# Five relays of a four-layer graph network: tiles normalised on GpSimd, float32 chunks transposed, parts split straight from PSUM

## The chip, the cores and the metric

One core of a Trainium2 chip runs one program for the whole network. The metric is the device time of one execution in microseconds (us), the median of several runs. A profile of one execution shows the five engines (TensorE, VectorE, ScalarE, GpSimd, SyncE) and the DMA queues; in its rows they are PE (its weight loads PEld), DVE, ACT, POOL and SP.

## The reference

Four layers work on x (2048 rows of 256 float32) and a symmetric adjacency matrix of 2048 x 2048. Each layer normalises x, clips it at zero, and adds its result to x.

```python
h = jnp.maximum(_layernorm(x, axis=-1), 0.0)
x = x + _L0_gnn_ref(h, adj, W)        # Wh = h @ W.T; softmax over neighbours of Wh @ Wh.T / (norms * norms.T + 1e-8); @ Wh
h = jnp.maximum(_layernorm(x, axis=-1), 0.0)
x = x + _L1_gnn_ref(h, adj, ...)      # leaky(mean of the first 64 neighbours @ W_nb.T + b_nb) + leaky(h @ W_line.T + b_line)
h = jnp.maximum(_layernorm(x, axis=-1), 0.0)
x = x + _L2_gnn_ref(adj, h, W, attn)  # hh = h @ W; softmax of leaky(s1_i + s2_j) over neighbours @ hh; elu
h = jnp.maximum(_layernorm(x, axis=-1), 0.0)
x = x + _L3_gnn_ref(h, adj, WQ, WK, WV, we, be)
# 8 heads: attn = softmax(Q K^T * scaling + energy, neighbours only); hard = (attn == row maximum) / 8; out = hard @ V
```

## The kernel before

The program runs ten stages, with a barrier of all engines between two of them (`stage_end`): load and mask preparation; **front 0**; the unit rows of layer 0; layer 0's attention; **front 1**; layer 1's sums; **front 2**; layer 2's attention; **front 3**; layer 3's hard attention. Within a stage each engine has its own list of instructions, written out by hand, and waits on semaphores.

A front (class `Front`) normalises x, transposes it and applies the layer's weights. x lies in SBUF as 16 row tiles of 128 x 256; four tiles make a chunk of 512 rows. Products keep float32 accuracy with two float16 parts of each operand, high and low, and three products: high-high, high-low, low-high (`TERMS`, `product`). That makes 24 matmuls for one output of a chunk.

The relay of one chunk g: VectorE has the row scales (`r2`, `nbias`) from the statistics (`bn_stats`, `bn_aggr`, a square root on ScalarE and three small steps). Then ScalarE writes four normalised and clipped tiles to `h32` (`relu`, L370). VectorE splits the chunk into `hn`: high (L348), then low (L350). TensorE transposes both, 16 blocks of float16 (L401), into two PSUM banks. ScalarE copies all of it to `hT` (L377), which has two buffers. TensorE multiplies (L424, `linear_rows`) into four banks; ScalarE copies these out as float32 (`post_act`: L458, L722, L724, L1282, L1287, L1292); VectorE splits the copy into the float16 parts that the layer's own stage reads (`post_dve`). `linear_rows` of chunk g waits until ScalarE has emptied the four banks of chunk g-1.

Front 0 has 256 output columns, front 1 has 512, front 2 has 258. Front 3 makes keys, queries and values (three times 24 matmuls a chunk: keys and queries with 512 moving columns, values with 256). Its keys and queries are saved to DRAM by SP (`save`, L1328) and gathered back (`rows_of_heads`, L1320) so that each head has its four product parts on 128 partitions: `k4` and `q4`.

The unit rows: `l0_unit_vector` scales the 16 tiles of Wh by the inverse of their norm and splits them; TensorE makes 16 float32 products that spread a column over a row (L509), then transposes 64 blocks (L520).

The hard attention (`l3_tensor`, `l3_vector`, `l3_scalar`) takes 16 row tiles; in each, for 8 heads, VectorE scans two halves of 1024 keys (L1464). `SLOTS` sets the order of the 16 scans of a tile: head by head, the second half one head behind the first. ScalarE makes the sign of each head's distances (`sign`, L1499), once both halves are scanned, and the mask of the next tile after head 5 (`mask`, L1512). The first scan of head h needs the sign of head h-4, whose buffer it takes. SP gathers the last key chunk and the queries of heads 4 to 7 in this stage (`l3_sync`), and TensorE waits for them at head 4 of tile 0.

## Time and profile before

| what | value |
|---|---|
| median of 3 runs | 1145.48 us (1144.25 to 1146.86) |
| the profiled execution's own time | 1146.21 us |
| its span in the profile | 1144.4 us |
| mean granted TensorE clock | 0.894 |
| busy: PE, DVE, ACT, POOL | 882.4, 868.7, 731.7, 123.8 us |

The span is what the profiler saw between the first and the last instruction; the execution's time has some 1.8 us around it. Busy time says how full an engine was, not what the others waited for.

### The profile page before, as it was taken

To read this page: it belongs to the slowest core of one execution; us is meant where nothing else is said; L and a number is where in the kernel's file an instruction comes from. 1 tells how busy PE (TensorE), PEld (TensorE's weight loads), DVE (VectorE), ACT (ScalarE), POOL (GpSimd) and SP (SyncE) were. 2 spreads that over 40 slices of the span, in tenths; PEclk is the share of its full clock that TensorE was granted. 3 is DMA by queue.
4 is the path that set the end of the run, shared out by engine and by line. 5 is a ranking of instruction groups with operands and counts; after the bars stand their busy time and mean duration, and the time that the engine had idled before them with its cause. 6 is when DMAs were issued, how large, how long until landed. Compare 5 with 4: busy or idle time off the path is not lost.

```text
span 1144.4 us, 22860 instructions
## 1 busy us (share of the span) xinstructions
PE 882.4 (77%) x8512; PEld 596.8 (52%) x8512; DVE 868.7 (76%) x1617; ACT 731.7 (64%) x834; POOL 123.8 (11%) x202
## 2 busy tenths in 40 slices
PE   2545699999578985529899875737889889889986
PEld 1535466666345664414555453404666666656665
DVE  3978578888644577578797576649999999999993
ACT  3973666666460101616677676439889889898883
POOL 1000000000006882001111000000001000000101
PEclk9568799999888998857999897958999999999999
DMA  9900000000000000000000001980000000000000
GB/s 346 387 1 1 1 1 2 1 0 1 10 1 1 1 1 1 1 0 1 1 1 1 1 2 55 279 190 1 11 11 18 9 9 9 18 9 9 10 20 11
DMA packets 25762, 40.98 MB, mean 36 GB/s; under 512 B 2401, under 2 KB 23137, under 8 KB 23649
## 3 DMA queue, kind: packets, MB, share of 16 engines
q1 hardware_dynamic: 21104, 35.92, 9.6%
q10 hardware_dynamic: 4592, 4.20, 1.1%
q8 instruction: 40, 0.66, 0.2%
q14 instruction: 26, 0.20, 0.1%
HBM read 31.72 MB, written 8.39 MB: 35 GB/s over the span
## 4 chain that ended last, share of the span: by engine, by line
issue 34%; PE 20%; DVE 7%; ACT 4%; POOL 2%; DMA 1%; SPq 1%; POOLq 0%; ACTq 0%; DVEq 0%
PE psum L424 3%; PE psum L815 2%; PE psum L813 2%; PE psum L1068 2%; PE psum L1069 2%; PE psum L1070 2%; PE psum L1054 1%; PE psum L1058 1%; DVE arena L1182 1%; PE psum L794 1%; PE psum L801 1%; POOL arena L1538 1%; PE psum L1056 1%; DVE arena L1195 1%; DMA qk_rows<-arena 1%
## 5 line engine op out<-in xcount | busy, mean ns | idle before, releaser
L1499 ACT ACTIVATE arena<-arena,row_min 128x2048 fp8e4<-128x2048 f32 x128 | 253.4, 1995 | 42.4 <-DVE row_min L1464 41.2
L1402 PE MATMUL psum<-arena 128*128 128x512 f16 x512 | 153.3, 407 | 65.4 <-DVE row_min L1464 42.5
L1464 DVE CUSTOM_DVE_ANT_0 arena<-psum,arena 128x1024 f32<-128x1024 f32 x128 | 155.9, 1219 | 15.3 <-PE psum L1402 13.5
L1464 DVE CUSTOM_DVE_ANT_0 arena<-psum,arena,row_min 128x1024 f32<-128x1024 f32 x128 | 163.6, 1279 | 2.0 <-PE psum L1402 1.1
L1415 PE MATMUL psum<-head_bit,arena 128*128 128x128 bf16 x2048 | 126.1, 220 | 3.1 <-issue 3.0
L1415 PEld LDWEIGHTS psum<-head_bit,arena 128*128 128x128 fp8e4 x2048 | 117.7, 98 | 19.5 <-issue 15.9
L1425 PEld LDWEIGHTS psum<-arena 128*128 128x128 fp8e4 x2048 | 80.2, 101 | 42.6 <-issue 34.8
L598 PE MATMUL psum<-arena 128*128 128x512 f16 (+1 forms) x384 | 95.8, 388 | 4.2 <-POOLq L140 4.2
L1402 PEld LDWEIGHTS psum<-arena 128*128 (+1 forms) x512 | 39.1, 100 | 106.7 <-issue 55.3
L1425 PE MATMUL psum<-arena 128*128 128x64 f16 x2048 | 86.5, 198 | 5.5 <-DVE arena L1473 4.5
L424 PE MATMUL psum<-arena 128*128 128x256 f16 (+2 forms) x480 | 78.5, 322 | 12.6 <-ACT arena L724 4.8
L1068 PE MATMUL psum<-arena 128*128 128x257 f16 x256 | 72.5, 283 | 7.8 <-ACT arena L1102 6.6
L401 PE MATMUL psum<-ident,arena 128*128 128x128 f16 x256 | 23.1, 263 | 68.0 <-DVE arena L350 67.9
L637 ACT ACTIVATE arena<-arena 128x512 f32<-128x512 f32 x64 | 40.3, 629 | 52.5 <-DVE arena L692 52.5
L1069 PE MATMUL psum<-arena 128*128 128x257 f16 x256 | 73.2, 286 | 0.0
L1070 PE MATMUL psum<-arena 128*128 128x257 f16 x256 | 72.4, 283 | 0.0
L572 PE MATMUL psum<-arena 128*128 128x257 f16 x256 | 69.8, 273 | 1.6 <-DVE arena L682 1.4
L1473 DVE TENSOR_SCALAR arena<-arena 128x1024 uint16<-128x1024 uint16 x128 | 54.0, 423 | 21.5 <-ACT arena L1505 16.8
L573 PE MATMUL psum<-arena 128*128 128x257 f16 x256 | 70.3, 275 | 0.0
L849 DVE SCALAR_TENSOR_TENSOR arena<-psum,arena 128x512 bf16<-128x512 f32 x64 | 45.1, 746 | 32.5 <-PE psum L794 32.5
L574 PE MATMUL psum<-arena 128*128 128x257 f16 x256 | 69.4, 271 | 0.0
L424 PEld LDWEIGHTS psum<-arena 128*128 128x128 f16 x480 | 46.6, 100 | 42.0 <-issue 8.9
(227 smaller groups left out, 1743.3 us busy)
## 6 DMA issues: line engine op xcount, KB each, us to landing
arena<-adj SPq DMA_DIRECT2D x16, 1024.0 KB, 8.1
arena<-qk_rows SPq DMA_DIRECT2D x48, 128.0 KB, 3.3
qk_rows<-arena SPq DMA_DIRECT2D x16, 256.0 KB, 4.0
arena<-x ACTq DMA_DIRECT2D x1, 2048.0 KB, 27.2
x_save<-arena SPq DMA_DIRECT2D x1, 2048.0 KB, 8.6
arena<-qk_rows SPq DMA_DIRECT2D x4, 512.0 KB, 9.6
arena<-x_save SPq DMA_DIRECT2D x16, 128.0 KB, 2.0
out<-arena SPq DMA_DIRECT2D x16, 128.0 KB, 1.7
```

What stands on the lines that cost most here:

```text
L424: last = pe.matmul(dst, lhs(a, k), rhs(b, k), start=(n == 0), stop=(n == len(TERMS) * K - 1))
L572: pe.matmul(o, e[:, 0, P * t:P * t + P], G[:, j, 0, 0:D + 1], start=(j == 0), stop=False)
L573: pe.matmul(o, e[:, 0, P * t:P * t + P], G[:, j, 1, 0:D + 1], start=False, stop=False)
L598: last = pe.matmul(dst, WhnT[:, a, k, P * j:P * j + P], WhnT[:, b, k, bass.ds(c * CH, CH)], start=(m == 1), stop=(m == 3 * K))
L1068: pe.matmul(o, e[:, 0, P * t:P * t + P], G[:, j, 0, 0:D + 1], start=(j == 0), stop=False)
L1069: pe.matmul(o, e[:, 0, P * t:P * t + P], G[:, j, 1, 0:D + 1], start=False, stop=False)
L1070: last = pe.matmul(o, e[:, 1, P * t:P * t + P], G[:, j, 0, 0:D + 1], start=False, stop=(j == T - 1))
L1402: last = pe.matmul(psum[:, 2 * buf + c, :], q4[:, h, bass.ds(n * P, P)], k4[:, h, HB * q + CH * c:HB * q + CH * c + CH], start=True, stop= ...
L1415: last = pe.matmul(psum[:, 6, c:c + P], picks[1 - par][:, h, P * j:P * j + P], head_bit[:, h], start=(h == 0), stop=(h == H - 1))
L1425: last = pe.matmul(psum[:, 7, 64 * h:64 * h + 64], hb[h % 2].bitcast(F8)[:, P * j:P * j + P], G[:, j, :, DH * h:DH * h + DH], start=(j == ...
L1464: dve.tensor_tensor_reduce(ms[h % 4][:, q], psum[:, 2 * buf:2 * buf + 2, :].rearrange("p a b -> p (a b)"), m3[par][:, HB * q:HB * q + HB], ...
L1499: act.activation(picks[par][:, h].rearrange("p (a b) -> p a b", a=2), ms[h % 4], ACT.Sign, bias=row_min[:, 1, h:h + 1], scale=-1.0, satura ...
```

## The change

- Fronts: statistics are aggregated row by row where they are made, and ScalarE's table for the square root is loaded at the end of the stage before (`sqrt_table`). GpSimd makes the normalised tiles, unclipped, except the first two, which ScalarE makes. TensorE transposes the float32 tiles, 8 blocks a chunk. ScalarE clips and rounds the transposed chunk from PSUM (`high`), VectorE takes the low part from PSUM (`low`). `hT` has four buffers. TensorE waits for the low part only at its first use.
- Hand-overs: the linear layer signals each half of a chunk; ScalarE copies halves from PSUM straight to their float16 high part, and VectorE makes the low part from PSUM. Banks are freed by halves. In front 3 keys, queries and values take two pairs of banks in turn.
- Unit rows: GpSimd scales the tiles, TensorE transposes them as float32, and its 16 spreading products come last; the low parts of Wh are made here.
- Front 1: GpSimd restores the diagonal behind its tiles.
- SP in front 3: x is saved first; a chunk's keys are gathered only after the next chunk's are saved; half of the gathers' number, twice the size. Queries beyond the first chunk, and the last keys of heads 4 to 7, are gathered in the hard attention's stage, which waits for them itself. Its tile 0 takes the scans in another order (`SLOTS_0`).

The core of the diff:

```diff
-        hn = [at(A_F + 8192 + 4096 * b, [2, TC, D], F16) for b in range(2)]
-        hT = [at(A_F + 16384 + 4096 * b, [2, K, CH], F16) for b in range(2)]
+        hT = [at(A_F + 8192 + 4096 * g, [2, K, CH], F16) for g in range(4)]
...
+            if isinstance(i, int):
+                row_aggregate(dve, front, i)
+
+        def row_aggregate(dve, front, i):
+
+            dve.wait_ge(front.stats, i + 1)
+            dve.bn_aggr(mv[:, i], st6[:, i]).then_inc(front.aggr, 1)
+
+        def sqrt_table(act):
+
+            act.activation(tiny[:, 10:11], ones32[:, 0:1], ACT.Sqrt)
...
+                def low(g):
+                    dve.wait_ge(self.hi_ok, g + 1)
+                    dve.scalar_tensor_tensor(hT[g][:, 1], tp32(g % 2), 0.0, hT[g][:, 0], ALU.max, ALU.subtract
+                                             ).then_inc(self.lo_ok, 1)
...
+            def pool(self, pool):
+                pool.wait_ge(self.stats, T + 4)
+                for g in range(C):
                     if g >= 2:
...
+                        pool.wait_ge(self.turned, g - 1)
+                    for t in range(2 if g == 0 else 0, TC):
+                        i = TC * g + t
+                        nc.gpsimd.tensor_scalar(h32[g % 2][:, t], xs[:, i], r2[:, i:i + 1], nbias[:, i:i + 1],
+                                                ALU.mult, ALU.add).then_inc(self.h_ok, 1)
...
+                for t in range(2):
+                    act.activation(h32[0][:, t], xs[:, t], ACT.Identity, scale=r2[:, t:t + 1], bias=nbias[:, t:t + 1]
+                                   ).then_inc(self.h_act, 1)
+
+                def high(g):
                     act.wait_ge(self.turned, g + 1)
...
+                    act.activation(hT[g][:, 0], tp32(g % 2), ACT.Relu).then_inc(self.hi_ok, 1)
...
+                            last = pe.transpose(tp32(g % 2)[:, k, P * t:P * t + P], h32[g % 2][:, t, P * k:P * k + P],
+                                                ident32[:])
...
+                if low and (b if rows_right else a) == 1:
+                    pe.wait_ge(*low)
...
+                    dve.scalar_tensor_tensor(G[:, r:r + 2, 1, 0:D], psum[:, bank:bank + 2, 0:D], G_DOWN,
+                                             G[:, r:r + 2, 0, 0:D], ALU.mult, ALU.subtract).then_inc(f.post_v, 1)
...
+                    nc.gpsimd.tensor_scalar(whn32[g % 2][:, t], gf[:, i], ucol[:, i:i + 1], 1.0, ALU.mult, ALU.mult
+                                            ).then_inc(l0b_v, 1)
...
+        SLOTS_0 = ([(h, 0) for h in range(4)] + [(0, 1), (1, 1)]
+                   + [s for h in range(2, 6) for s in ((h + 2, 0), (h, 1))] + [(6, 1), (7, 1)])
...
+                        if isinstance(n, int) and n == 0:
+                            act.wait_ge(q_saved, 16 * K * C)
...
+        def restore_pool(pool):
+            nc.gpsimd.tensor_scalar(diag_blocks, diag_save, NEG, 0.0, ALU.mult, ALU.add).then_inc(dg, 1)
```

TensorE's row in front 0, before (L401 turns float16 parts, L424 is the linear layer):

```order
L401 MATMUL psum<-ident,arena 128x128 x32
L424 MATMUL psum<-arena 128x256 x24
L401 MATMUL psum<-ident,arena 128x128 x16
L424 MATMUL psum<-arena 128x256 x24
L401 MATMUL psum<-ident,arena 128x128 x16
L424 MATMUL psum<-arena 128x256 x48
```

And now, in the same place (L409 turns float32 tiles, L430 is the linear layer):

```order
L409 MATMUL psum<-ident,arena 128x128 x16
L430 MATMUL psum<-arena 128x256 x24
L409 MATMUL psum<-ident,arena 128x128 x8
L430 MATMUL psum<-arena 128x256 x24
L409 MATMUL psum<-ident,arena 128x128 x8
L430 MATMUL psum<-arena 128x256 x48
```

The order of chunks is the same; each transposes half as many blocks, in float32.

ScalarE's row in front 0, before (L362 the root, L370 the normalised tiles, L377 the turned chunk, L458 the result):

```order
L362 ACT_TABLE_LOAD
L362 ACTIVATE cols<-cols 128x16
L370 ACTIVATE arena<-arena,cols 128x256 x8
L377 ACTIVATE arena<-psum 128x2048
L370 ACTIVATE arena<-arena,cols 128x256 x4
L377 ACTIVATE arena<-psum 128x2048
L458 ACTIVATE arena<-psum 128x1024
L370 ACTIVATE arena<-arena,cols 128x256 x4
L377 ACTIVATE arena<-psum 128x2048
L458 ACTIVATE arena<-psum 128x1024
```

And now (L330 closes the stage before; L381 the root, L384 two tiles, L389 the high part, L468 and L469 the result's halves in float32 and as high part):

```order
L330 ACT_TABLE_LOAD
L330 ACTIVATE tiny<-ones 128x1
L381 ACTIVATE cols<-cols 128x16
L384 ACTIVATE arena<-arena,cols 128x256 x2
L389 ACTIVATE arena<-psum 128x1024 x2
L468 ACTIVATE arena<-psum 128x512
L469 ACTIVATE arena<-psum 128x2x256
L468 ACTIVATE arena<-psum 128x512
L469 ACTIVATE arena<-psum 128x2x256
L389 ACTIVATE arena<-psum 128x1024
```

The table load has moved ahead of the barrier, 14 of 16 tiles are gone from this engine, and the result leaves in halves.

SP's row in front 3 and the start of the hard attention, before (L1328 saves, L1320 gathers, L1344 saves x):

```order
L1328 DMA qk_rows<-arena 128x2x512 x4
L1320 DMA arena<-qk_rows 32x4x512 x12
L1344 DMA x_save<-arena 128x16x256
L1328 DMA qk_rows<-arena 128x2x512 x4
L1320 DMA arena<-qk_rows 32x4x512 x12
L1328 DMA qk_rows<-arena 128x2x512 x4
L1320 DMA arena<-qk_rows 32x4x512 x12
L1328 DMA qk_rows<-arena 128x2x512 x4
L1320 DMA arena<-qk_rows 32x4x512 x8
L1320 DMA arena<-qk_rows 32x4x2048 x4
L1320 DMA arena<-qk_rows 32x4x512 x4
L1557 DMA arena<-x_save 128x256 x2
```

And now (L1369 saves, L1361 gathers, L1376 saves x):

```order
L1376 DMA x_save<-arena 128x16x256
L1369 DMA qk_rows<-arena 128x2x512 x6
L1361 DMA arena<-qk_rows 32x8x512 x4
L1361 DMA arena<-qk_rows 32x4x512 x4
L1369 DMA qk_rows<-arena 128x2x512 x4
L1361 DMA arena<-qk_rows 32x8x512 x4
L1369 DMA qk_rows<-arena 128x2x512 x4
L1361 DMA arena<-qk_rows 32x8x512 x4
L1361 DMA arena<-qk_rows 32x4x512 x4
L1369 DMA qk_rows<-arena 128x2x512 x2
L1361 DMA arena<-qk_rows 32x4x512 x8
L1361 DMA arena<-qk_rows 32x8x1536 x4
```

The saves of a chunk's keys have moved ahead of the gathers of the chunk before it, x is saved first, gathers have become fewer and larger, and most queries come last, as four gathers of 1536 rows.

## Rows read from the trace of the kernel before

**Rows 1.** Engines' busy time (instructions) in the stretch of front 3.

```profile
690.00:732.00 42.00, 30.53 (x215) 19.32 (x216) 24.73 (x44) 26.16 (x31) 0.00 (x0) 0.87 0.50 155
```

**Rows 2.** Timeline of front 0: start us, us, engine, line, operation.

```profile
64.77 5.33 DVE L316 BATCH_NORM_STATS2 st<-arena 128x6 f32<-128x256 f32 x16
70.30 1.17 DVE L334 BATCH_NORM_AGGREGATE mv<-st 128x2 f32<-128x6 f32 x16 [0.21 <-POOLq L140]
73.80 0.18 DVE L342 SCALAR_TENSOR_TENSOR cols<-mv,cols 128x16 f32<-128x16 f32 x1
...
78.21 3.77 PE L401 MATMUL psum<-ident,arena 128*128 128x128 f16 x32 [12.07 <-DVE arena L350]
82.05 3.12 PE L424 MATMUL psum<-arena 128*128 128x256 f16 x24
...
105.59 0.08 DVE L471 DVE_READ_ACCUMULATOR2_ANT cols<- 128x1 f32 x1
```

**Rows 3.** Timeline of front 1.

```profile
307.61 0.43 DVE L316 BATCH_NORM_STATS2 st<-arena 128x6 f32<-128x256 f32 x1
...
312.97 0.17 DVE L342 SCALAR_TENSOR_TENSOR cols<-mv,cols 128x16 f32<-128x16 f32 x1
...
344.10 5.34 PE L424 MATMUL psum<-arena 128*128 128x512 f16 x24 [2.21 <-ACT arena L724]
...
351.26 1.23 DVE L738 TENSOR_TENSOR arena<-arena 128x1024 f16<-128x1024 f32 x1
```

**Rows 4.** Timeline of front 2.

```profile
460.55 0.17 DVE L342 SCALAR_TENSOR_TENSOR cols<-mv,cols 128x16 f32<-128x16 f32 x1
...
487.32 1.22 DVE L738 TENSOR_TENSOR arena<-arena 128x1024 f16<-128x1024 f32 x1
```

**Rows 5.** Timeline of front 3.

```profile
693.26 0.17 DVE L342 SCALAR_TENSOR_TENSOR cols<-mv,cols 128x16 f32<-128x16 f32 x1
...
735.34 1.23 DVE L1307 TENSOR_TENSOR arena<-arena 128x1024 f16<-128x1024 f32 x1
...
743.53 2.56 SPq L1328 DMA_DIRECT2D qk_rows<-arena  x4
```

**Rows 6.** The last save in the chain; and the page's DMA issues.

```profile
744.00 4.25 DMA qk_rows<-arena
...
arena<-qk_rows SPq DMA_DIRECT2D x4, 512.0 KB, 9.6
```

**Rows 7.** Timeline of the hard attention's tile 0 and the next one's first scan.

```profile
750.62 2.00 ACT L1512 ACTIVATE arena<-arena,sc 128x2048 f32<-128x2048 uint8 x1 [9.72 <-DVE sc L1486]
...
753.91 1.22 DVE L1464 CUSTOM_DVE_ANT_0 arena<-psum,arena 128x1024 f32<-128x1024 f32 x1 [3.41 <-PE psum L1402]
...
769.34 1.22 DVE L1464 CUSTOM_DVE_ANT_0 arena<-psum,arena 128x1024 f32<-128x1024 f32 x1 [7.16 <-PE psum L1402]
...
780.78 1.23 DVE L1464 CUSTOM_DVE_ANT_0 arena<-psum,arena 128x1024 f32<-128x1024 f32 x1 [0.75 <-ACT arena L1512]
```

**Rows 8.** Groups by line and form: busy us, mean ns of one, idle before.

```profile
L938 POOL TENSOR_SCALAR arena<-arena 128x256 f32<-128x256 f32 x16 | 8.6, 537 | 1.3
L937 POOL TENSOR_SCALAR arena<-arena 128x256 f32<-128x256 f32 x16 | 17.2, 1076 | 1.4
L849 DVE SCALAR_TENSOR_TENSOR arena<-psum,arena 128x512 bf16<-128x512 f32 x64 | 45.1, 746 | 32.5 <-PE psum L794 32.5
L1117 ACT ACTIVATE arena<-psum 128x512 f32<-128x512 f32 x64 | 38.0, 594 | 38.4 <-PE psum L1058 38.3
L509 PE MATMUL psum<-ident,cols 128*128 128x128 f32 x32 | 5.8, 365 | 8.0 <-DVE cols L487 8.0
```

**Rows 9.** Windows, TensorE alone: busy (instructions), granted clock, DMA.

```profile
700.40:701.20 0.80, 0.69 (x10) 0.90 0.00 0
```

**Rows 10.** Timeline, the unit rows' last step.

```profile
125.76 2.06 ACT L535 ACTIVATE arena<-psum 128x512 f32<-128x512 f32 x4
```

**Rows 11.** One VectorE line of layer 1: ns min/median/max.

```profile
L878 DVE SCALAR_TENSOR_TENSOR arena<-arena x4: 1224/1225/1627, 407.5 to 453.2; 128x1024 f32<-128x1024 f32 x4
```

More of the change, by code:

```diff
@@ L373, in turn @@
[L373 to L383 removed]
+                act.wait_ge(self.stats, T + 4)
@@ L386, in scalar @@
-                turn(2)
+                high(2)
                 self.post_act(act, 1)
-                turn(3)
+                high(3)
                 self.post_act(act, 2)
@@ L699, in l0_vector @@
             l0_chunks(dve, chunk)
+            for t in range((C - 2) * TC):
+                row_aggregate(dve, fronts[1], t)
             for part in range(3 * TC + 1):
@@ L1267, in l3_linear @@
+        def l3_linear(pe, f, g):
+            pe.wait_ge(f.hi_ok, g + 1)
+            for which, w, out in ((0, wsk, k_lin), (1, wsq, q_lin)):
+                l3_pair_free(pe, g, which)
                 for d in range(K):
-                    last = product(pe, psum[:, bank + d, :], lambda hl, k: w[:, hl, k, P * d:P * d + P],
-                                   lambda hl, k: hT[g % 2][:, hl, k])
-                last.then_inc(out, 1)
-            pe.wait_ge(f.post_a, 3 * g + 2)
+                    product(pe, psum[:, l3_pair(g, which) + d, :], lambda hl, k: w[:, hl, k, P * d:P * d + P],
+                            lambda hl, k: hT[g][:, hl, k], (f.lo_ok, g + 1), rows_right=True).then_inc(out, 1)
+            l3_pair_free(pe, g, 2)
@@ L1345, in l3_lay_sync, with chunk @@
-            save(sp, 1, k_c, C - 1, k_saved)
-            save(sp, 0, q_c, C - 1, q_saved)
+            def chunk(g):
+                return slice(CH * g, CH * g + CH)
+            sp.dma_start(x_save, xs).then_inc(xs_ld, 16)
+            save(sp, 1, k_c, 0, k_saved)
+            save(sp, 0, q_c, 0, q_saved)
+            save(sp, 1, k_c, 1, k_saved_odd)
+            sp.wait_ge(k_saved, 16 * K)
+            for r in range(4):
+                rows_of_heads(sp, k4, 1, 0, H, r, r % 2, chunk(0), k_early)
@@ new lines, in l3_lay_sync @@
+            sp.wait_ge(q_saved, 16 * K)
+            for r in range(4):
+                rows_of_heads(sp, q4, 0, 0, H // 2, r, r // 2, chunk(0), q_ld[0])
+            save(sp, 0, q_c, 1, q_saved)
+            save(sp, 1, k_c, 2, k_saved)
+            sp.wait_ge(k_saved_odd, 16 * K)
+            for r in range(4):
+                rows_of_heads(sp, k4, 1, 0, H, r, r % 2, chunk(1), k_early)
+            save(sp, 0, q_c, 2, q_saved)
+            save(sp, 1, k_c, 3, k_saved_odd)
+            sp.wait_ge(k_saved, 16 * K * 2)
@@ L1347, in l3_lay_sync @@
+            for r in range(4):
+                rows_of_heads(sp, k4, 1, 0, H, r, r % 2, chunk(2), k_early)
+            sp.wait_ge(k_saved_odd, 16 * K * 2)
+            for r in range(4):
+                rows_of_heads(sp, k4, 1, 0, H // 2, r, r % 2, chunk(3), k_late[0])
+            save(sp, 0, q_c, 3, q_saved)
             sp.wait_ge(xs_ld, 16)
-            sp.wait_ge(k_saved, 16 * K * C)
-            for r in range(4):
-                rows_of_heads(sp, k4, 1, 0, 4, r, r % 2, slice(CH * (C - 1), N), k_ld[0])
```

386 lines of the change are left out of this document (182 added, 204 removed).

## The prediction

> **What bounds the kernel now.** I read the stretches by engine first. In the front of layer 3 [rows 1] no engine is full: TensorE is busy for 30.5 of 42 us, VectorE for 24.7, ScalarE for 26.2, GpSimd for nothing. It is a relay, so I read the timeline next. In front 0 [rows 2] the row scales are ready at S = 73.98 (start and length of the last small VectorE step); the first float16 transpose starts at 78.21, and the first matmul of the linear layer at 82.05, which is S + 8.07. Then each chunk's 24 matmuls wait for ScalarE and VectorE again, and VectorE ends at 105.67. Fronts 1 to 3 repeat the pattern [rows 3 to 5]. In front 3 the queue is late too: VectorE has split the last keys at 736.57, but SP issues their save only at 743.53, behind twelve gathers; the save then takes 4.25 us to land, and only then come the last gathers [rows 5, 6]. In the hard attention VectorE stands idle for 7.16 us inside the first row tile, for scores whose keys and queries are still on their way [rows 7]. So the order to read in is: who hands over to whom, and what lies ahead of it in its queue.
>
> **The change part by part.** The sum is made against the profiled execution's own 1146.2 us (span 1144.4 and 1.8 around it), which lies 0.7 above the median.
>
> A, until S. Statistics are aggregated row by row, and ScalarE's table is loaded at the end of the stage before. In front 0, the 16 statistics took 5.33 us, pipelined; now each aggregate waits for its own: 0.43 and a hand-over of 0.02, and 0.07 for the aggregate (1.17 / 16), 0.53 in all, so 8.5: 3.2 more. Off the path go the block of aggregates with its hand-over (1.4) and a table load of 1.28, so that of the 3.88 us between the last statistic and S some 1.4 remain: 2.5 less. Net 0.7 lost. In front 1 the gap was 308.04 to 313.14, 5.1 us, with the restored diagonal in it, which goes to GpSimd behind its tiles; now 1.4, and 0.8 for four serial rows: 2.9 gained. The restored diagonal is hidden, since GpSimd has over 15 us left in that front; without that cover its price is up to some 9 us (eight times the dearer row of 128x256 in [rows 8]). Front 2 had no table load: 1.2 gained, 0.9 lost to eight serial rows, 0.3. Front 3 is front 0's gap with 0.8 lost: 1.7. A is 4.2.
>
> B, from S to the first matmul. Now GpSimd normalises (six tiles before the first linear layer, two more on ScalarE), TensorE turns each float32 tile as it comes, ScalarE takes the high part, and VectorE the low part beside it. The price of a tile is bounded by [rows 8]: mult and add with immediates 0.41 (plus 0.09 between), max and mult 1.07. Ours is mult and add with two column scalars; I take 0.6, near the row with the same operations. A float32 transpose is bounded below by a float16 one, 3.77 / 32 = 0.12 at half clock [rows 2], and above by the float32 product of the same shape, 5.8 us for 16 of them, 0.36 [rows 8]; I take 0.24, and 0.12 at full clock, the middle, as neither row has this form. So the first matmul starts at 6 x 0.6, two transposes 0.5, hand-over and pipe 0.4: S + 4.5 instead of 8.07. Four fronts gain 3.6 each, 14.4. The clock takes some of it back. Front 0's first linear layer took 3.12 where a full-speed one takes 2.65 and 0.14 of pipe; in front 3, where the first product comes at 701.5, the clock stood at 0.90 before it, over 700.4 to 701.2, three us after the first transpose [rows 9]. Now the transposes are thin and the linear layer earlier, so about 2.2 us of it lie at half speed: 1.1 lost in each. B is 10.0.
>
> Here a rule of the Trainium skill (TensorE: Matmul & The Clock Gate, Part 4: PE-mode transpose) speaks against the change: transposes do not count as busy for the clock. By that rule, the clock would start to rise only with the linear layer. The trace of this kernel does not agree (0.90 during transposes).
>
> C, from the first matmul to the stage's end. With halves handed over from PSUM, float16 parts made beside each other, and four hT buffers, only TensorE's own work should remain: 24 matmuls of 256 columns take 2.65 (0.11 each), of 512 columns 5.27 (5.34 in [rows 3], less the pipe). Turning the last two chunks is 0.96 each; a tail follows: two ScalarE halves of 0.59 and VectorE's 0.4 to 0.75 [rows 8]. Front 0: 23.6 before, 4 x 2.65 + 1.9 + 1.6 = 14.1 now, 9.5 gained. Front 1: 31.3 before, 4 x 5.27 + 1.9 + 1.9 = 24.9, 6.4 gained. Front 2: 19.7 before (S + 8.07 to 488.54), 14.7 now with half a microsecond of bank waits: 5.0. The work that TensorE covers is 3.1 us a chunk on ScalarE (a whole copy of 0.95, four halves of 0.53) and 2.7 on VectorE, below TensorE's 3.6; were they above, each would add the difference. In front 3 the last keys end it: S + 4.5 + 1.1 + three chunks of 8.0 + 1.9 + 2.65 for the last keys' products + 3.0 for their split = S + 37. SP then is free (its chunk-2 gathers stand behind this save now): two issues 0.9, landing 4.1, four gathers 1.9, the query save 0.9, barrier 0.3: S + 45.1. Before it was 56.9 (693.44 to 750.3, which is 0.3 before ScalarE's first step of the next stage). Of these 11.8 us B has 2.5, so 9.3 are left. C is 30.2. SP's queue now waits for keys of chunk 1 before it gathers chunk 0; queued behind are gathers that nothing needs until the attention.
>
> D, the hard attention. Its first scan began 3.6 us after the stage's start for want of a DMA; now ScalarE's mask ends it (0.3 + 2.0): 1.25 gained. Tile 0 took 26.9 us (753.91 to 780.78) [rows 7]. The new slot order uses the first key halves of four heads first. Less stalls of 7.16 and 0.75, a scan takes 1.18; ScalarE's sign, like its mask, takes 2.0. So ScalarE's sign of head 0 starts after slot 4, delays slot 6 by 0.9, and its mask for tile 1 ends 21.4 after the first scan: 5.5 gained. What is late next are the deferred queries, 3.1 MB, issued 6 us into the stage and needed at 23.7; four gathers of 0.5 MB took 9.6 to land [rows 6], so 15 at that rate, just inside. D is 6.7.
>
> E, the unit rows of layer 0. Before: 105.9 to 127.8, 21.9 us [rows 10]. Now GpSimd can start 0.9 in, shares its time with VectorE's two diagonal steps (2.4), and takes 16 x 0.6 = 9.6; the last transposes 0.5, then 16 float32 products at half clock 6.1, and a copy 0.6: 20.2. If nothing is shared, 17.8. I take 2.5 gained. That GpSimd and VectorE do hold each other up is in [rows 11]: the same VectorE step with two SBUF inputs took 1.22 alone and 1.63 beside GpSimd. In the fronts VectorE reads PSUM and one SBUF tile, as L849 did for 64 times beside a busy GpSimd at 0.746 in the mean [rows 8].
>
> The skill (SBUF — State Buffer) says that a VectorE step with two SBUF inputs and a GpSimd step that reads SBUF exclude each other; both rows agree with it.
>
> F: aggregates inside the attention loops, 28 rows of 0.2, lie beside TensorE, which is busier there; 0 to 2, I take 1 lost.
>
> Sum: 4.2 + 10.0 + 30.2 + 6.7 + 2.5 - 1 = 52.6, so 1093.6 for a profiled run and 1092.9 for the median: 1093.
>
> **The rivals.** (1) GpSimd is slow: 1.15 us a tile, the max-and-mult row. For it: the column scalars may leave the fast form; against it: the operations are those of the 0.41 row. The first matmul comes at S + 7.3, and chunks 2 and 3 wait for tiles: 3.6 lost in fronts 0 and 2, 1.7 in 1 and 3, 16 x 0.55 = 8.8 in the unit rows, 19.4: 1112. (2) The float32 transpose costs the float32 product, 0.36 and 0.2: 2.8 in each front and 1 in the unit rows: 1105. (4) DMA: deferred queries land behind the 1.5 MB issued before them, so tile 1 waits 4 to 6 us: 1098. (5) Slower: one mechanism, GpSimd as the bound of all five relays. Beyond 1.15 us each further 0.1 us a tile costs 14 tiles in four fronts and 16 in the unit rows, 7 us; the 33 us that rival 1 leaves are gone at 1.6 us a tile, and at 1.7 the kernel takes 1150. For it: GpSimd's longest instruction of this shape took 1.45, once VectorE was busy; against it: the mean was 0.54.
>
> The skill (GPSIMD Engine Reference, 3. Performance versus the Vector engine) calls GpSimd the wrong choice for elementwise work, about twice as slow as VectorE. At twice VectorE's time a tile would be near the 0.6 assumed here, so by that rule the sum hardly moves.
>
> **How the numbers follow.** My forecast has 0.50, rival 1 0.15, rival 2 0.17, rival 3 0.06, rival 4 0.07, rival 5 0.05. The low end: cheap transposes (1.1 a front), an early clock (1 a front), nothing shared in the unit rows (1.6): 10 less, 1083. The high end takes in rivals 1 to 4: 1113. Changes of 0.2% (2.3 us) are about what a measurement of this kernel can tell. Of the six cases five are faster by far more: faster 0.94, same 0.01, slower 0.05.
>
> **What would show it.** A: no table load between the aggregates and S. B: the first linear matmul at S + 4.5, tiles on GpSimd at 0.6 apart, transposes at 0.24 and 0.12. C: TensorE without gaps over 0.5 us from there; fronts of about 20, 31 and 20 us from S, and the hard attention's stage 45 us after the last S. D: no DMA wait in tile 0, and tile 1's first scan bound by ScalarE's mask. E: unit rows of 18 to 20 us. It would be wrong if tiles came over 1 us apart, if TensorE waited for low parts, or if the time between the last keys and the stage's end stayed above 12 us.

## The result, and the profile after

The changed kernel took 1088.46 us in the median of 4 executions (1084.36 to 1098.84), the kernel before 1145.38 beside it: a ratio of 0.951 (95% interval 0.946 to 0.956), 56 to 57 us less, where 1093 and a range of 1083 to 1113 were forecast. The execution that was profiled is the slowest of the four, 1098.84 us. Medians and ranges here are of all executions; one of the experiment "lag" (1094.96 us) fell in a slower state and is left out of its ratio.

```profile
span 1097.1 us, 22528 instructions
```

Front 0 (answers to [rows 2]), timeline in the same columns. S is again the end of the last small VectorE step (here L354), at which the row scales are ready. L326 aggregates, L376 normalises, L358 takes a low part, L409 turns, L430 is the linear layer, L482 the front's last work.

```profile
73.28 0.18 DVE L326 BATCH_NORM_AGGREGATE mv<-st 128x2 f32<-128x6 f32 x1
...
74.70 0.17 DVE L354 SCALAR_TENSOR_TENSOR cols<-mv,cols 128x16 f32<-128x16 f32 x1
75.07 8.09 POOL L376 TENSOR_SCALAR arena<-arena,cols 128x256 f32<-128x256 f32 x14 [38.22 <-DVE cols L354]
75.66 3.30 PE L409 MATMUL psum<-ident,arena 128*128 128x128 f32 x16 [9.07 <-ACT arena L384]
78.79 0.60 PE L430 MATMUL psum<-arena 128*128 128x256 f16 x4
79.97 2.36 PE L430 MATMUL psum<-arena 128*128 128x256 f16 x20 [0.58 <-DVE arena L358]
...
86.53 5.52 PE L430 MATMUL psum<-arena 128*128 128x256 f16 x48
93.42 0.08 DVE L482 DVE_READ_ACCUMULATOR2_ANT cols<- 128x1 f32 x1
```

S is 74.87. The first linear matmul stands at S + 3.92 (before S + 8.07). TensorE then waits once, 0.58 us for the first low part, and never again; the front ends at S + 18.6 (before S + 31.7). A wait for low parts was one of the prediction's signs of being wrong: it came, but once, and small. The tiles on GpSimd come 0.58 apart; the time of one, with the smallest, median and largest in ns, is:

```profile
L376 POOL TENSOR_SCALAR arena<-arena,cols x56: 552/559/834, 75.1 to 674.6; 128x256 f32<-128x256 f32 x56
```

The clock in this front, windows of TensorE (length, busy, instructions, granted clock): it had begun to rise ahead of 78.79, when nothing but transposes had been issued.

```profile
77.60:78.80 1.20, 1.20 (x9) 0.65 0.00 0
78.80:79.80 1.00, 0.59 (x6) 1.00 0.00 0
```

In the second profile of the same kernel ("again", below) it rose only at about 80.1, 1.3 us into the products:

```profile
78.80:80.00 1.20, 1.20 (x7) 0.50 0.00 0
```

Front 1 (answers to [rows 3]), front 2 ([rows 4]) and front 3 with SP's last save ([rows 5, 6]), timelines. L757 is the last low part of a front, L1337 the low part of the last keys, L1369 a save:

```profile
292.03 0.17 DVE L354 SCALAR_TENSOR_TENSOR cols<-mv,cols 128x16 f32<-128x16 f32 x1
...
302.72 5.34 PE L430 MATMUL psum<-arena 128*128 128x512 f16 x24
...
320.55 0.69 DVE L757 SCALAR_TENSOR_TENSOR arena<-psum,arena 128x512 f16<-128x512 f32 x1 [1.90 <-ACT arena L744]
```

```profile
430.22 0.17 DVE L354 SCALAR_TENSOR_TENSOR cols<-mv,cols 128x16 f32<-128x16 f32 x1
...
449.68 0.69 DVE L757 SCALAR_TENSOR_TENSOR arena<-psum,arena 128x512 f16<-128x512 f32 x1 [0.64 <-ACT s L747]
```

```profile
689.36 15.76 PE L430 MATMUL psum<-arena 128*128 128x512 f16 x96
...
701.49 1.23 DVE L1337 TENSOR_TENSOR arena<-arena 128x1024 f16<-128x1024 f32 x1
...
708.96 1.23 SPq L1369 DMA_DIRECT2D qk_rows<-arena  x2
```

Front 1 lasts 29.0 from S (before 39.3), front 2 20.0 (27.8). In front 3 the last keys are split at S + 35.3 (S = 667.43), and the hard attention's mask starts at S + 43.3 (before S + 57.2).

The unit rows (answers to [rows 10]; L520 scales a tile, L552 is the last copy), and the hard attention's tile 0 with tile 1's first scan ([rows 7]; L1571 is the mask, L1460 the scores, L1521 a scan):

```profile
94.65 10.99 POOL L520 TENSOR_SCALAR arena<-arena,cols 128x256 f32<-128x256 f32 x16 [11.49 <-DVE cols L497]
...
109.94 2.06 ACT L552 ACTIVATE arena<-psum 128x512 f32<-128x512 f32 x4 [2.50 <-DVE arena L487]
```

```profile
710.72 2.00 ACT L1571 ACTIVATE arena<-arena,sc 128x2048 f32<-128x2048 uint8 x1 [4.96 <-DVE sc L1543]
713.29 1.23 DVE L1521 CUSTOM_DVE_ANT_0 arena<-psum,arena 128x1024 f32<-128x1024 f32 x1 [2.69 <-PE psum L1460]
721.48 1.23 DVE L1521 CUSTOM_DVE_ANT_0 arena<-psum,arena 128x1024 f32<-128x1024 f32 x1 [1.11 <-issue]
734.97 4.72 PE L1460 MATMUL psum<-arena 128*128 128x512 f16 x10 [4.08 <-DMA arena<-qk_rows]
736.23 1.22 DVE L1521 CUSTOM_DVE_ANT_0 arena<-psum,arena 128x1024 f32<-128x1024 f32 x1 [2.81 <-PE psum L1460]
```

The 7.16 us stall is gone, tile 0 takes 22.9 in place of 26.9, and what ends it is a new wait: tile 1's first scores wait for a DMA, the deferred queries, until 734.97.

By segments (us between the same points of three profiles; the second of the changed kernel is the experiment "again"):

| | before | after, first profile | after, second | gained, second |
|---|---|---|---|---|
| to S of front 0 | 73.98 | 74.87 | 74.58 | -0.6 |
| S0 to S1 (front 0, unit rows, layer 0) | 239.2 | 217.3 | 218.3 | 20.9 |
| S1 to S2 (front 1, layer 1) | 147.6 | 138.2 | 137.0 | 10.6 |
| S2 to S3 (front 2, layer 2) | 232.7 | 237.0 | 230.0 | 2.7 |
| S3 to the mask (front 3) | 57.2 | 43.3 | 43.0 | 14.2 |
| mask to the end | 393.8 | 386.4 | 385.9 | 7.9 |

One row doesn't fit: front 2 became 7.8 us shorter, and yet S2 to S3 is 4.3 longer in the first profile and 2.7 shorter in the second. This, and a spread of 14 us where before had 2.6, is what most experiments are about.

### The profile page after: what moved, and what is told of

It is laid out like the page before. It is cut to its first block, busy times and chain, and to the rows that moved or that the text cites. A ratio compares the mean times of both kernels' runs of the same rounds, so it can differ in the third digit from the quotient of the medians.

```text
span 1097.1 us, 22528 instructions
## 1 busy us (share of the span) xinstructions
PE 890.1 (81%) x8352; PEld 598.3 (55%) x8352; DVE 842.5 (77%) x1576; ACT 699.5 (64%) x822; POOL 165.7 (15%) x275
## 4 chain that ended last, share of the span: by engine, by line
issue 35%; PE 18%; POOL 7%; DVE 7%; ACT 3%; DMA 0%; SPq 0%; POOLq 0%; ACTq 0%; DVEq 0%
PE psum L430 3%; PE psum L1092 2%; PE psum L1093 2%; PE psum L1094 2%; PE psum L1078 2%; PE psum L1082 2%; POOL arena L961 2%; DVE arena L1206 1%; PE psum L1080 1%; POOL arena L963 1%; POOL arena L964 1%; POOL arena L960 1%; POOL arena L1597 1%; PE psum L409 1%; DVE arena L1219 1%
## 5 line engine op out<-in xcount | busy, mean ns | idle before, releaser
L1460 PE MATMUL psum<-arena 128*128 128x512 f16 x512 | 153.4, 407 | 55.7 <-DVE row_min L1521 43.0
L1521 DVE CUSTOM_DVE_ANT_0 arena<-psum,arena,row_min 128x1024 f32<-128x1024 f32 x128 | 163.7, 1281 | 1.8 <-PE psum L1460 0.8
L1521 DVE CUSTOM_DVE_ANT_0 arena<-psum,arena 128x1024 f32<-128x1024 f32 x128 | 155.9, 1220 | 9.2 <-PE psum L1460 6.4
L1483 PEld LDWEIGHTS psum<-arena 128*128 128x128 fp8e4 x2048 | 78.8, 100 | 42.2 <-issue 33.8
L615 PE MATMUL psum<-arena 128*128 128x512 f16 (+1 forms) x384 | 92.9, 379 | 1.0 <-POOLq L142 1.0
L1460 PEld LDWEIGHTS psum<-arena 128*128 (+1 forms) x512 | 38.9, 100 | 98.3 <-issue 42.9
L1092 PE MATMUL psum<-arena 128*128 128x257 f16 x256 | 77.1, 301 | 7.9 <-ACT arena L1126 6.6
L430 PE MATMUL psum<-arena 128*128 128x256 f16 (+2 forms) x480 | 77.2, 320 | 1.0 <-DVE arena L358 0.6
L1093 PE MATMUL psum<-arena 128*128 128x257 f16 x256 | 77.8, 304 | 0.0
L1094 PE MATMUL psum<-arena 128*128 128x257 f16 x256 | 77.1, 301 | 0.0
L376 POOL TENSOR_SCALAR arena<-arena,cols 128x256 f32<-128x256 f32 x56 | 30.8, 568 | 303.6 <-DVE cols L354 303.6
L589 PE MATMUL psum<-arena 128*128 128x257 f16 x256 | 69.8, 273 | 2.4 <-DVE arena L699 2.4
L1141 ACT ACTIVATE arena<-psum 128x512 f32<-128x512 f32 x64 | 38.0, 594 | 52.7 <-PE psum L1082 52.7
L1597 POOL TENSOR_TENSOR arena<-arena 128x256 f32<-128x256 f32 x16 | 11.7, 729 | 392.5 <-ACT arena L1585 392.5
L590 PE MATMUL psum<-arena 128*128 128x257 f16 x256 | 70.3, 275 | 0.0
L591 PE MATMUL psum<-arena 128*128 128x257 f16 x256 | 69.4, 271 | 0.0
```

The costliest lines, as they stand in the source:

```text
L430: last = pe.matmul(dst, lhs(a, k), rhs(b, k), start=(n == 0), stop=(n == len(TERMS) * K - 1))
L589: pe.matmul(o, e[:, 0, P * t:P * t + P], G[:, j, 0, 0:D + 1], start=(j == 0), stop=False)
L590: pe.matmul(o, e[:, 0, P * t:P * t + P], G[:, j, 1, 0:D + 1], start=False, stop=False)
L615: last = pe.matmul(dst, WhnT[:, a, k, P * j:P * j + P], WhnT[:, b, k, bass.ds(c * CH, CH)], start=(m == 1), stop=(m == 3 * K))
L1092: pe.matmul(o, e[:, 0, P * t:P * t + P], G[:, j, 0, 0:D + 1], start=(j == 0), stop=False)
L1093: pe.matmul(o, e[:, 0, P * t:P * t + P], G[:, j, 1, 0:D + 1], start=False, stop=False)
```

## The experiments

Twelve kernels, four at a time on one chip, each timed in five rounds. Ratios are to the kernel before beside them.

**again.** No edit.

> The changed kernel once more, nothing edited. Its four executions so far lie between 1084.4 and 1098.8 us, those of the kernel before within 2.6. Theory (clock): the spread is TensorE's granted clock in layer 2's attention. In the profiled execution that stage took 217 us from the end of front 2 to the scales of front 3, with some 55 us of it at half clock while TensorE was busy, against 24 us at half clock in the kernel before. So a new profile with a total near 1085 shows that stage near 205, and every other stage within 1.5 us of the first profile. Rival (DMA or the hard attention): the difference between the two profiles lies in the hard attention or in the load stage. If the new profile is again near 1098 with the same dips, the longer stage belongs to the change.

1090.71 us (1087.62 to 1092.05, n = 5), ratio 0.952 (0.950 to 0.954). Nothing outside layer 2 differs by more than 1.3 us between the two profiles; S2 to S3 differs by 7.0. Windows of TensorE at the chunk boundaries of layer 2's attention (busy, granted clock), first profile, then the second:

```profile
526.00:529.00 3.00, 0.79 (x6) 1.00 0.00 0
529.00:539.00 10.00, 10.00 (x41) 0.50 0.00 0
...
613.00:615.00 2.00, 0.00 (x0) 0.84 0.00 0
615.00:634.00 19.00, 18.85 (x72) 0.50 0.00 1
```

```profile
521.00:524.00 3.00, 0.79 (x6) 0.97 0.00 0
524.00:531.00 7.00, 7.00 (x28) 0.53 0.00 0
...
568.00:578.00 10.00, 10.00 (x40) 0.51 0.00 0
```

TensorE stands for 2.2 us, until ScalarE has copied the chunk's sums, and right behind it is granted half clock (1.2 GHz) although it is busy all the time: in the rows above for 10 and 19 us in one profile, 7 and 10 in the other. The kernel before has the same pause, and its profile half clock behind two of them, for 3 and 7 us. I summed TensorE's busy time in windows of 1 us below a clock of 0.75, from the end of front 2 to S3: 54 us in the first profile, 41 in the second, 29 before. Over nine profiles of kernels with this attention unchanged and no matmuls added it runs from 25 to 54, and the stage from the end of front 2's last matmul to S3 from 205.3 to 218.6; a line through them gives 0.46 us for each us at half clock. The new profile was not near 1085 us, so the theory's number (a stage of 205) could not be seen; at 1090 the stage took 212.2, and 6.4 of the 8.5 us between the two profiled executions lie in it. That is the theory's place; the rival (DMA, hard attention) fell.

The Trainium skill (TensorE: Matmul & The Clock Gate, Part 1: The HAM clock gate) says that a kernel's slow start differs from run to run and costs under 1% of a span. The variation is here; the size isn't: 54 us at half clock, at 0.46, are 25 us (an estimate), 2.3%, and they lie in mid-kernel, which that sentence doesn't speak of.

**take_early.** ScalarE copies the sums one step earlier:

```
-        TAKE_AT, ELU_AT = 2, (4, 7, 10, 13)
+        TAKE_AT, ELU_AT = 1, (4, 7, 10, 13)
```

> Layer 2's attention: ScalarE copies a finished chunk's four sums out of PSUM one step earlier (before, and not behind, the copy of the next scores). In the profiles so far TensorE stands for 2.1 us at each of the three chunk boundaries until that copy, and in most of them the granted clock falls to half right there, for 3 to 21 us in which TensorE is busy all the time. Theory (clock dips come from these gaps): the gaps shrink to under 0.7 and the dips at the boundaries go; 3 x 1.5 of gap and 10 to 35 us less at half clock, at 0.45 us each: 9 to 20 us faster than the changed kernel, and a smaller spread. Rival (the gap moves): ScalarE now waits for the sums, its exponentials come late, TensorE stands elsewhere, and the time stays within 3 us.

1077.72 us (1073.98 to 1084.52, n = 6), ratio 0.942 (0.939 to 0.945): some 10 to 11 us faster than the changed kernel by the ratios. Pauses of 0.35 stand where 2.2 stood. No boundary is followed by half clock any more, and the one stretch left in the loop comes behind another pause, of 1.3 us, which every profile has:

```profile
521.74 0.27 PE L1092 MATMUL psum<-arena 128*128 128x257 f16 x1 [0.35 <-ACT arena L1126]
```

```profile
521.00:524.00 3.00, 2.65 (x18) 1.00 0.00 0
524.00:534.00 10.00, 9.84 (x72) 1.00 0.01 2
...
589.00:592.00 3.00, 1.65 (x14) 1.00 0.02 5
592.00:602.00 10.00, 9.67 (x40) 0.51 0.00 0
```

S2 to S3 is 216.2, with 23 us at half clock. At that clock the line above gives 204 for the stage without front 2 (193.4 + 0.46 x 23), and it took 198.4: 5 to 6 us are the pauses and ScalarE's order, the rest the clock, as far as one profile can divide it. More profiles bear on the link: in the ten of kernels with the pause of 2.2 us (before aside), half clock begins within some 3 us of the pause's start at 24 of 30 boundaries; in the three with the copy moved (this one, best and best_fill), at none of nine. The spread is 10.5, not smaller than the 4.4 of "again"; that part of the expectation missed.

**fill_l2.** Matmuls added in the prologue of layer 2's attention (`filler(n)` issues n of 240 columns into an unused PSUM bank):

```
+            filler(12)
+            for k in range(2 * TC):
+                pe.wait_ge(nearest_ok, k + 1)
+                filler(10)
+            filler(20)
...
             def rows(c):
```

> In the 17 us in which TensorE waits for the constants of layer 2's attention, 112 matmuls of 240 columns are added that write an unused PSUM bank, released in groups as VectorE goes on, so that TensorE is busy until its work comes. Nothing of the computation changes. Theory (clock): in the profiles so far the clock is at half when the work comes and stays there for 13 to 23 us of busy TensorE; with it at full from the start, 6 to 11 us are saved, less 0 to 2 if the last added ones run at half clock and hold up the work. Rival (the clock has nothing to do with what TensorE did before): the half-clock stretch at the start of the attention remains, and the time is the same or 1 to 3 slower.

1089.48 us (1088.72 to 1095.07), ratio 0.954 (0.952 to 0.957): nothing gained. The clock did reach 2.4 GHz in the prologue, but fell again just behind the thin start of the work itself:

```profile
466.00:474.00 8.00, 7.96 (x79) 1.00 0.01 2
474.00:479.00 5.00, 3.08 (x16) 1.00 0.00 0
480.00:496.00 16.00, 15.67 (x60) 0.50 0.00 1
```

So neither theory nor rival as I put them. With the added matmuls the clock was up before the work, and then fell behind the first five us of the work itself, 0.62 busy. That the thin start is what let it fall is my reading; no run makes that start denser and nothing else.

**scalar_norm.** ScalarE normalises in place of GpSimd:

```
-                        nc.gpsimd.tensor_scalar(h32[g % 2][:, t], xs[:, i], r2[:, i:i + 1], nbias[:, i:i + 1],
-                                                ALU.mult, ALU.add).then_inc(self.h_ok, 1)
...
+                norm(0)
+                norm(1)
                 high(0)
+                norm(2)
                 high(1)
                 self.post_act(act, 0)
+                norm(3)
```

> ScalarE normalises all 16 tiles of each front (0.55 each) in place of GpSimd; the rest of the change stays. Theory (GpSimd takes work off a chain): first linear matmul at S + 5.6 in place of S + 3.9 to 4.2; in fronts 0 and 2 ScalarE then has 2.2 + 0.95 + 1.7 to 2.3 = 4.9 to 5.4 a chunk against TensorE's 3.7, so another 3.5 to 4.5; in fronts 1 and 3 TensorE's 6.2 and 8.9 a chunk cover it. 1.4 x 4 + 8 = some 14 us slower than the changed kernel measured beside it, fronts 0 and 2 by 5 to 6, fronts 1 and 3 by 1.5. Rival (ScalarE has idle time enough and GpSimd merely replaces it): no more than 6 us slower, all of it before the first matmul.

1099.11 us (1095.23 to 1101.57), ratio 0.959 (0.957 to 0.962): 8 us slower than "again" beside it. Front 0's timeline:

```profile
75.04 4.04 ACT L381 ACTIVATE arena<-arena,cols 128x256 f32<-128x256 f32 x8 [0.74 <-DVE cols L354]
```

```profile
80.05 0.61 PE L428 MATMUL psum<-arena 128*128 128x256 f16 x4 [0.24 <-ACT arena L386]
...
88.76 5.64 PE L428 MATMUL psum<-arena 128*128 128x256 f16 x48 [0.73 <-ACT arena L467]
```

The first matmul comes at S + 5.05 (4.22 in "again"), and TensorE's last linear matmul ends 2.0, 0.5, 2.5 and 1.6 later in the four fronts, 6.6 in all. ScalarE does a tile in 0.50, not 0.55, and front 0's last chunks wait 0.7, where I had 1.2 to 1.7 a chunk. GpSimd's part of the gain is real and small: 8 us lie nearer the rival's 6 than the theory's 14, but only 3.3 of the 6.6 stand ahead of the first matmul, where the rival had all of it.

**turn_twice.** Each transpose of the fronts issued twice:

```
-                        for k in range(K):
+                        for k in (0, 1, 0, 1):
```

> Each float32 transpose in the fronts is issued twice, onto the same place; 32 more in each front. Theory (TensorE alone sets the fronts): a chunk's 8 more cost 1.04 at full clock, so 2.1 in each front for chunks 2 and 3, and at the start, at half clock, four transposes of 0.2 to 0.24 a tile are slower than GpSimd's 0.56, so the first matmul comes 2 to 3 later: 4 to 5 a front, 16 to 20 us in all. Rival (the relay of ScalarE, VectorE and GpSimd sets the pace): chunks 2 and 3 hide it, 8 us or less. If the clock is reached earlier because TensorE is busier, the first linear layer takes 2.65 and not 2.78 to 3.1, and gives back up to 1 a front.

1097.56 us (1096.12 to 1105.81), ratio 0.961 (0.957 to 0.964): 7 slower. Front 0:

```profile
75.38 6.44 PE L409 MATMUL psum<-ident,arena 128*128 128x128 f32 x32 [9.07 <-ACT arena L384]
81.65 2.78 PE L430 MATMUL psum<-arena 128*128 128x256 f16 x24
84.27 1.91 PE L409 MATMUL psum<-ident,arena 128*128 128x128 f32 x16
```

A transpose costs 0.11 at full clock ((1.91 - 1.04) / 8) and at most 0.20 at the start. In this profile the clock was at full by 81.0, before any product had been issued:

```profile
81.00:81.60 0.60, 0.60 (x7) 0.97 0.00 0
```

The linear layers end 4.0, 2.6, 3.4 and 4.5 later than in "again": 14.4, near the theory's 16 to 20 and far from the rival's 8. That the total shows only 7 is layer 2's clock again, by the profiles: this one has the least time at half clock, 25 us against 41, worth 7. A total alone would have given the case to the rival.

**whole.** Hand-overs by whole chunks in fronts 0 to 2:

```
-                    if g >= 1 and t % 2 == 0:
-                        f.bank_free(pe, 2 * (g - 1) + t // 2)
+                    if g >= 1 and t == 0:
+                        f.bank_free(pe, 2 * (g - 1) + 1)
...
-                act.wait_ge(f.lin_ok, 2 * g + half + 1)
+                act.wait_ge(f.lin_ok, 2 * g + 2)
```

> In fronts 0 to 2 hand-overs by whole chunks again: ScalarE waits for all four banks of a chunk, TensorE for all four to be free. Everything else of the change stays. Theory (halves matter): TensorE waits for ScalarE's four copies (2.3; 1.7 in front 2) and in fronts 1 and 2 VectorE's first half, less the 1.0 of turning: front 0 1.3 x 2 + 2.3 + 1.1 at the tail = 6, front 1 2.1 x 2 + 3.1 + 1.1 = 8, front 2 1.5 x 2 + 2.5 + 0.9 = 6: 20 us slower. Rival (the gain came from reading PSUM directly and from four hT buffers, halves add little): at most 8 us slower.

1116.94 us (1110.98 to 1118.83), ratio 0.974 (0.972 to 0.977): 26 slower. Front 1:

```profile
312.26 5.34 PE L430 MATMUL psum<-arena 128*128 128x512 f16 x24 [2.27 <-DVE arena L757]
...
330.92 7.03 PE L430 MATMUL psum<-arena 128*128 128x512 f16 x24 [3.14 <-DVE arena L757]
```

The waits, 2.27 twice and 3.14, are those expected (2.1, 2.1 and 3.1). Fronts 0 to 2 end their linear layers 5.2, 11.8 and 5.1 later, 22 in all; front 1's surplus over 8 are products that twice took 7.03 in place of 5.34, partly at half clock behind the waits (granted 0.67 over the first 3 us of each). Of the pieces that were taken out, halves are the largest.

**slots_old, q_late, slots_q.** Tile 0 in the old order; the wait for deferred queries moved from tile 1 to tile 2; both:

```
-            return SLOTS_0 if isinstance(n, int) and n == 0 else SLOTS
+            return SLOTS
...
-                    if isinstance(n, int) and n == 1 and s == 0:
-                        pe.wait_ge(q_ld[2], 16 * 4)
...
+            if between:
+                between()
             with eng.Fori(1, T // 2 - 1) as i:
...
-            steps(pe, step)
+            steps(pe, step, lambda: pe.wait_ge(q_ld[2], 16 * 4))
```

> Hard attention, tile 0 in the order of the kernel before (second half of head 0 in the third place), the rest of the change stays. Theory (the order hides the last keys' gather): the third scan waits for chunk 3's keys, whose gather is issued as the stage ends and lands some 3 to 4 after it, so a stall of 1 to 2 in tile 0, but ScalarE's first sign comes 2 scans earlier, and heads 4 to 7 wait for their queries and keys as before: the span from the stage's start to tile 1's first scan goes from 25.5 to 27 or 28. Rival (order worth nothing): within 0.5 of 25.5.

> The changed kernel with one wait moved: TensorE awaits the deferred queries (columns 512 and up) ahead of tile 2 and not ahead of tile 1, which needs none of them; the first tile that does is tile 4. Theory (my rival 4 holds in small: tile 1's first scan is bound by that DMA): from the stage's mask to tile 1's first scan 24.3 in place of 25.4 to 26.0, now bound by ScalarE's second mask; 1 to 2 us faster. Rival (the deferred gathers slow other transfers or the scan waits for the mask anyway): within 0.5 of 25.5.

> The same moved wait, and tile 0 in the slot order of the kernel before. With the old order alone tile 0 ran without a stall, ScalarE's second mask ended 22.0 after the first began, and only the deferred queries held tile 1 until 26.3. Theory (the new order costs time, since ScalarE's first sign comes two scans later; the stall that it should avoid is already gone by the queue's order): tile 1's first scan 22.0 to 22.5 after the mask, 3 to 4 us faster than the changed kernel. Rival (another wait, the queries or late keys of heads 4 to 7, appears): 24 or more.

1092.61, 1091.46 and 1088.54 us (ratios 0.954, 0.952, 0.949, each within 0.003), all within the changed kernel's spread, so the profiles have to tell. Of slots_old, q_late and slots_q in turn, tile 1's first scores or first scan:

```profile
729.78 4.57 PE L1460 MATMUL psum<-arena 128*128 128x512 f16 x10 [6.05 <-DMA arena<-qk_rows]
```

```profile
728.36 1.23 DVE L1521 CUSTOM_DVE_ANT_0 arena<-psum,arena 128x1024 f32<-128x1024 f32 x1 [1.89 <-ACT arena L1571]
```

```profile
724.52 1.22 DVE L1521 CUSTOM_DVE_ANT_0 arena<-psum,arena 128x1024 f32<-128x1024 f32 x1 [0.75 <-ACT arena L1571]
```

From the start of the first mask to tile 1's first scan: 25.5 and 26.0 in the changed kernel, 26.4 with the old order, 24.8 with the moved wait, 22.1 with both. With the old order tile 0 had no stall at all, where I expected one of 1 to 2 us; its last keys were in time. So the old order alone changed little, 0.4 to 0.9, less than the theory's 1.5 or more, and the moved wait alone gave 0.7 to 1.2, at the low end of what I had. Only both together free the start: the new order, by itself, delays ScalarE's first sign and costs 2.7, once the queries no longer hide it. Of the 3.9 us of slots_q, tiles 1 and 2 give back 1.5: the last scan comes at mask + 358.5, in place of 360.9. And from the mask to the end of the profile it is 385.3 against 385.9 and 386.4, so little of it reaches the total in that profile.

**lag.** Aggregates two rows behind:

```
             if isinstance(i, int):
-                row_aggregate(dve, front, i)
+                for j in (i - 2,) if i < T - 1 else (T - 3, T - 2, T - 1):
+                    if j >= (8 if front is fronts[1] else 0):
+                        row_aggregate(dve, front, j)
```

> The aggregate of a row's statistics is issued two rows later, so that VectorE does not wait for the statistics it has just issued; only the last three stand at the end. Theory (my part A: serial rows cost 0.53 in place of 0.33): S of front 0 comes 2.5 to 3.2 earlier, S of fronts 1 to 3 gains 0.3 to 0.8 each at the end of the attention before it: 4 to 5 us faster in the sum of profiles' segments, which the spread of single executions may hide. Rival (the DMA of x or the constants end the load stage): S of front 0 moves by less than 0.5.

1081.18 us (1078.39 to 1094.96), ratio 0.947 (0.943 to 0.951). A row now takes 0.39 in place of 0.53, and S of front 0 is 72.37, 2.2 earlier than in "again":

```profile
65.66 0.39 DVE L318 BATCH_NORM_STATS2 st<-arena 128x6 f32<-128x256 f32 x1
...
66.05 0.39 DVE L318 BATCH_NORM_STATS2 st<-arena 128x6 f32<-128x256 f32 x1
```

S0 to S1 and S1 to S2 gain 0.7 and 1.2: on its own the edit shows some 4. The rest of the 9 us between the two profiled executions is mostly layer 2's clock (28 us at half, against 41, worth 6). The ratios, each to the kernel before on the same chip, differ by less, 0.947 against 0.952, some 6 us.

**best** and **best_fill**: take_early, lag, the moved wait and the old order; then also added matmuls, 30 ahead of the first group and 12 beside the first scores.

> Four edits together on the changed kernel: the sums copied one step earlier in layer 2's attention, aggregates two rows later, the moved wait, and the old slot order of tile 0. Theory (independent pieces): 1088 to 1090 less some 10 to 12, less 4, less 3.5: a median of 1069 to 1073. Rival (they share the same gain, or the clock takes it back): 1075 or more.

> The four edits and the added matmuls in layer 2's prologue, now with 30 ahead of the first group in place of 12, and 12 more beside the first scores, so that no pause over 1 us is left between them and the work. With the first version the clock was at full for the last 13 us of the prologue but fell to half at 479, after five us in which TensorE was busy for 0.6 of the time, and stayed there for 16. Theory (pauses just ahead of the work throw the clock back): the half-clock stretch at the start of the attention goes, 4 to 8 us faster than without it, 1063 to 1068. Rival (filling TensorE does not hold the clock through the thin start): the same as without it or up to 2 slower.

1070.96 us (1064.69 to 1074.28), ratio 0.936 (0.935 to 0.938), 1.6% below the changed kernel's ratio; and 1071.38 (1063.71 to 1077.61), 0.935 (0.932 to 0.938). The median of best lies in the middle of the 1069 to 1073 that the sum of the pieces gave. The added matmuls bring nothing here either, where 1063 to 1068 was expected: the rival held. In their profile the clock is again at half for 11 us from 477 on, and for 14 more behind a pause of 1.4. One line of layer 2's sums, L1094 of best, which is L1092 of the changed kernel: 275 ns a matmul and 2.2 us of waits, where the changed kernel's first profile has 301 and 7.9.

```profile
L1094 PE MATMUL psum<-arena 128*128 128x257 f16 x256 | 70.3, 275 | 2.2 <-DVE arena L1225 1.2 <-ACT arena L1128 1.1
```

```profile
L1092 PE MATMUL psum<-arena 128*128 128x257 f16 x256 | 77.1, 301 | 7.9 <-ACT arena L1126 6.6 <-DVE arena L1223 1.2
```

## Why the prediction was right, point by point

The forecast was a gain of 52.6; the second profile, near the median, shows 55.7. My terms, laid on the six segments of the table in its order (F, 1 lost, left out), are -0.7, 17.4, 9.2, 9.2, 11.8 and 6.7; the second profile shows -0.6, 20.9, 10.6, 2.7, 14.2 and 7.9. The relays gained more than forecast, 8.5 us over the segments that gained more, and layer 2 gave 6.5 back, so that the total is nearer than its terms is luck. The mechanism, fewer waits in each hand-over, is what the rows show.

- **A**, until S. Front 0 lost 0.9 and 0.6 (0.7 forecast), at 0.53 a row; "lag" shows that this loss was the serial waits. No table load is left between the aggregates and S: from the last statistic to S it now takes 1.6 in every front (1.4 forecast), before 3.9, 5.1, 2.6 and 3.9.
- **B**. Right in mechanism, S + 3.9 to 4.2 against 4.5. Tiles 0.56 to 0.58 (0.6 forecast), transposes 0.11 and at most 0.20 (0.12 and 0.24), both on the cheap side. The clock was at full by 78.8 in the first profile; in the second it rose at 80.1, and the first linear layer took 3.41 in place of 2.78, so 0.6 lost where 1.1 was assumed.
- **C**. "whole" and "turn_twice" bear it out: what is added to TensorE's waits or to its work comes out at the fronts' ends, so TensorE's own work is what remains. From S the fronts last 18.6, 29.0 and 20.0, against about 20, 31 and 20; in front 3 the keys are split at S + 35.3 (37) and the mask starts at S + 43.3 (45.1 for the stage). All within 2 us.
- **D**. 7.4 gained from mask to end (7.9 in the second profile), against 6.7; but that nearness is luck, for the two pieces of the sum brought less. The first scan starts 2.6 after the mask's start, before 3.3: 0.7 gained where I took 1.25. Tile 0 takes 22.9 from its first scan, where I had 21.4: 4.0 gained where I took 5.5. The other 2.7 lie in tiles 1 to 15 (1.7) and behind the last scan (1.0), where I had forecast nothing, and no run says why.
  The term that was mis-sized is the transfer of the deferred queries, "15 at that rate, just inside". Their four gathers were issued from 715.57 on, and the scores that waited for them start at 734.97: 19.4, not 15. ScalarE's mask came as forecast (its end 21.7 after the first scan), and tile 1 had to wait 1.2 longer; with that wait moved (q_late) the scan starts 0.7 to 1.2 earlier. And the new order, which I counted as the means, cost 2.7 behind that wait. The stall of 7.16 is gone with the old order too (slots_old), so what removed it must lie in SP's part of the change (its order, the larger gathers, the deferred queries); no run gives the old queue back.
- **E**. The unit rows take 18.3 (93.71 to 112.00) in place of 21.9, 3.6 gained where I took 2.5. GpSimd's 16 tiles took 10.99 in a row, 0.69 in the mean (0.6 assumed), beside VectorE's long steps at the start. No run takes this part out alone.
- **F**. 1 lost was forecast; "lag" gives back 0.7 and 1.2 in the segments of layers 0 and 1, which hold a part of A too, so 1 to 2 in all.
- **Not in the sum**: TensorE's clock in layer 2. From 29 us at half in the one profile of before to 41 in the mean of nine profiles, at 0.46: an estimate of 5 to 6 us lost, if the one profile of before is typical. Without it the median would be near 1083, the range's low end.

The rivals: 1 and 5 fell with 0.56 a tile, 2 with 0.11 a transpose, 3 with the clock of front 0: the first linear layer took 3.41 in the second profile, where one at full speed takes 2.78, so most of it was not at half. With it falls the rule of the Trainium skill cited there (TensorE: Matmul & The Clock Gate, Part 4: PE-mode transpose), that transposes don't count: in the first profile and in "turn_twice" the clock rose while nothing else had been issued, though in "again" only behind 1.3 us of products. Rival 4 is true in small, about 1 us in place of 4 to 6.

What stays open: whether the change itself makes layer 2's clock worse. Before has one profile, and the pause of 2.2 us is in both kernels. Each execution's mean granted clock was measured too. In nine executions of the changed kernel the time falls as the clock rises (correlation -0.81), and so it does in take_early, fill_l2, lag, best and best_fill (-0.89 to -0.96). But in "turn_twice" the two slowest, 1104 and 1106 us, have clocks of 0.923 and 0.916, no lower than the others' 0.912 to 0.916, and the executions of before, spread over some 6 us in each of three sets of 11, show no such link (0.0 to 0.4). So the clock goes with the larger part of the changed kernel's spread, not with all of it. Why one such pause is followed by 3 us at half clock and another by 20 was not settled.

## What to carry to other kernels

When a front is a relay, count what each hand-over waits for, and make the piece handed over smaller: halves were worth 26 us here, moving the elementwise step to an idle engine 8. The float32 transposes, the split straight from PSUM, the unit rows and SP's new queue have no run of their own, so how the other 20-odd us divide among them is not shown. A wait written where data might be needed (tile 1) and not where it is (tile 4) hides behind a stall as long as the stall is there; look at it again when the stall goes. And before an edit is judged by a total, compare the segments that it doesn't touch: layer 2's stage alone, which no edit of the fronts touched, ran from 205 to 219 us, more than most edits moved.

## What I had not expected of the hardware

TensorE was granted half clock for 3 to 20 us while it was busy without a gap, behind pauses of 1.3 to 2.2 us. It cost time only where TensorE set the pace: in the hard attention, where VectorE's scans do, profiles with 31 to 37 us at half clock took within 2 us of each other (385.9 with 31, 385.6 with 36). And keeping TensorE busy with added matmuls ahead of the work did not help when the work itself began thinly.
